# An attention and feed-forward layer on eight cores: dummy matmuls at the start, norms moved, the identity folded into Wt, the last sums on VectorE

### What does this kernel compute?

```python
x = hidden_states                       # (8, 4096, 1024) f32, one of the 8 per core
xn = (x - mean(x)) / sqrt(var(x) + 1e-5)

# s: additive attention on xn, 16 heads of 64
mixed_q, mixed_k = xn @ Wq + bq, xn @ Wk + bk
q_w = softmax(((mixed_q @ Wqa + bqa) / 8), axis=sequence)
pooled_q = sum over the sequence of q_w * mixed_q          # one vector of 1024
mixed_qk = mixed_k * pooled_q
k_w = softmax(((mixed_qk @ Wka + bka) / 8), axis=sequence)
pooled_k = sum over the sequence of k_w * mixed_qk         # one vector of 1024
s = (pooled_k * mixed_q) @ Wt + bt + mixed_q

# g: gate from the feed-forward part
y = square(relu(xn @ W_fc.T)) @ W_proj.T                   # 1024 -> 4096 -> 1024
mem = 0
for 5 steps: mem = 0.9 * mem + y - (mem > 1); spk = (mem > 1) of the new mem
g = silu(sum(spk) / 5)
out = x + s * g
```

### What was edited?

- Ahead of the transposes TensorE makes 80 matmuls of ones by ones into a bank that is overwritten later. The identity and three small loads are issued by ScalarE ahead of the opening barrier, and the clearing of semaphores there is shared by three engines in place of four.
- The norms of block 2 (tiles 4, 5) come three hidden tiles earlier, and so do its transposes. The statistics of tiles 6 and 7 and the norm of tile 6 move into the first pass (hidden tiles 28, 30, 31); only the norm of tile 7 is behind it. The transposes of block 3 come behind three of `first_ymm`'s products, not ahead of or behind all four.
- The one that adds Wq: VectorE adds the identity to the diagonal blocks of the scaled Wt, and the two matmuls with the identity in each of the 32 units go. The constant row's parts are made as columns (16 matmuls of one column in place of eight of 256 and four of 128), bt and bq are added by VectorE, which makes diagonals of the columns, and TensorE spreads them by ones.
- At the end VectorE makes the sum of tile 30 too, by halves in another order, and the four stores go in that order.

```diff
--- before.py
+++ after.py
@@ -77,11 +77,12 @@
 WQ_AT = {64: (0, 3), 68: (3, 6), 72: (6, 8)}
 WK_AT = {WK0 + 3 * i: 8 + i for i in range(8)}
 
-BN1_AT = {22: 4, 23: 5}
-NORM1_AT = {25: 4, 26: 5}
-TR1_AT = {28 + cp: (2, cp) for cp in range(4)}
+BN1_AT = {19: 4, 20: 5, 28: 6, 30: 7}
+NORM1_AT = {22: 4, 23: 5, 31: 6}
+TR1_AT = {25 + cp: (2, cp) for cp in range(4)}
 
 NSPLIT = 4
+NWARM = 80
 
 FIRST_ORDER = (2, 3, 0, 1)
 SPIKE1_AT = {G0 + 2 + i + i // 2: i for i in range(20)}
@@ -99,8 +100,8 @@
             + [f"lp{i}" for i in range(6)]
             + ["st_cnt0", "st_cnt1", "xf0", "xf1", "cr0", "cr1", "lx0", "lx1", "so0", "so1", "sot"])
 ENG_SEMS = ["wcast", "bias", "bn", "rstd", "norm", "tr", "trev", "trev_d", "xcp", "wqc", "qsc", "qsev", "ksc", "ksev", "pool",
-            "hmm", "relu", "sqr", "ymm", "y0", "yev_a", "yev_d", "spk", "pkw", "mmu", "mev", "cbm", "cbev", "pet", "dvt", "act",
-            "crow", "ind", "csum", "tsilu", "tmul", "tadd_d", "tadd_p", "fmm", "fsum", "fsilu", "fmul", "fadd"]
+            "hmm", "relu", "sqr", "ymm", "y0", "yev_a", "yev_d", "spk", "pkw", "pkh", "ccol", "cdg", "mmu", "mev", "cbm", "cbev", "pet", "dvt", "act",
+            "crow", "ind", "csum", "tsilu", "tmul", "tadd", "fmm", "fsum", "fsilu", "fmul", "fadd"]
 
 
 def counts(names):
@@ -172,8 +173,15 @@
         for gt in range(4):
             nc.sync.dma_start((X if gt < 2 else YS)[:, (gt % 2) * 1024:(gt % 2) * 1024 + 1024],
                               x_d[gt * 128:(gt + 1) * 128, :]).then_inc(sem[first[gt]], 16)
+        for n in ("li", "lc"):
+            nc.scalar.sem_clear(sem[n])
+            first.append(n)
+        nc.scalar.dma_start(I128[:], I128_d.ap()).then_inc(sem["li"], 16)
+        nc.scalar.dma_start(SMF[:, 32:56], bcol_d.ap()).then_inc(sem["lc"], 16)
+        nc.scalar.dma_start(CNT[:].bitcast(F32)[:, 0:256], Wa_d.ap()).then_inc(sem["lc"], 16)
+        nc.scalar.dma_start(CNT[:].bitcast(F32)[0:1, 256:288], ba_d.ap()).then_inc(sem["lc"], 16)
         for i, n in enumerate([n for n in DMA_SEMS + ENG_SEMS if n not in first]):
-            (nc.tensor, nc.scalar, nc.vector, nc.gpsimd)[i % 4].sem_clear(sem[n])
+            (nc.tensor, nc.gpsimd, nc.vector)[i % 3].sem_clear(sem[n])
         nc.all_engine_barrier()
         block = e(nc.Block())
 
@@ -198,7 +206,8 @@
         S3 = SC[:].rearrange("p (t h) -> p t h", h=H)
         SHT = SC[:].rearrange("p (t h) -> p h t", h=H)
 
-        CROW = XSB[0:1, 0:1024]
+        CCOL = PQ
+        CDG = SC[:].bitcast(BF16)
         CB = XS[:]
         FT = HR[:, 6144:8192].bitcast(F32)
 
@@ -383,14 +392,10 @@
                     load_final(sp, t)
             for t in range(30, NT):
                 load_final(sp, t)
-            for nh in range(2):
-                sp.wait_ge(sem["tadd_p"], 1)
-                sp.dma_start(out_d[30 * 128:31 * 128, nh * 512:(nh + 1) * 512],
-                             x_slot(30)[:, nh * 512:(nh + 1) * 512]).then_inc(sem["sot"], 16)
-            for nh in range(2):
-                sp.wait_ge(sem["tadd_d"], nh + 1)
-                sp.dma_start(out_d[31 * 128:32 * 128, nh * 512:(nh + 1) * 512],
-                             x_slot(31)[:, nh * 512:(nh + 1) * 512]).then_inc(sem["sot"], 16)
+            for i, (t, nh) in enumerate(((30, 0), (31, 0), (30, 1), (31, 1))):
+                sp.wait_ge(sem["tadd"], i + 1)
+                sp.dma_start(out_d[t * 128:(t + 1) * 128, nh * 512:(nh + 1) * 512],
+                             x_slot(t)[:, nh * 512:(nh + 1) * 512]).then_inc(sem["sot"], 16)
             sp.wait_ge(sem["sot"], 64)
 
         def load_final(sp, t):
@@ -480,9 +485,6 @@
                     cnt_store(b - 1, (j - 16) // 10)
                 if g - 1 in FINAL_AT and FINAL_AT[g - 1] % 2 == 1 and FINAL_AT[g - 1] < 60:
                     out_store(FINAL_AT[g - 1] // 2)
-            po.wait_ge(sem["tmul"], 2)
-            po.wait_ge(sem["xf0"], 16 * (NT // 2))
-            po.tensor_tensor(x_slot(30), x_slot(30), gate(30), ALU.add).then_inc(sem["tadd_p"], 1)
             po.wait_ge(sem["so0"], 16 * (NT // 2 - 1))
             po.wait_ge(sem["so1"], 16 * (NT // 2 - 1))
 
@@ -674,24 +676,21 @@
                 if u >= 2:
                     pe.wait_ge(sem["mev"], u - 1)
                 pk = pkw_slot(eb)
+                if i == 0:
+                    pe.wait_ge(sem["pkh"], 2 * (eb + 1))
                 if i < 8:
                     o = PS[6 + u % 2][:, 0:256]
                     for fc in range(CH):
                         w = fc * 1024 + i * 128
-                        pe.matmul(o, HR[:, w:w + 128], pk[:, fc * 256:(fc + 1) * 256], start=(fc == 0), stop=False)
+                        ins = pe.matmul(o, HR[:, w:w + 128], pk[:, fc * 256:(fc + 1) * 256], start=(fc == 0),
+                                        stop=(fc == 7))
+                else:
+
                     for e2 in range(2):
-                        w = (2 * eb + e2) * 1024 + i * 128
-                        ins = pe.matmul(o[:, e2 * 128:(e2 + 1) * 128], HR[:, w:w + 128], I128[:],
-                                        start=False, stop=(e2 == 1))
-                else:
-                    o = PS[6 + u % 2][0:1, 0:256]
-                    for fc in range(CH):
-                        pe.matmul(o, BCB[:, fc:fc + 1], pk[:, fc * 256:(fc + 1) * 256], start=(fc == 0), stop=False)
-                    for e2 in range(2):
-                        for bc in (0, 16):
-                            col = bc + 2 * eb + e2
-                            ins = pe.matmul(o[:, e2 * 128:(e2 + 1) * 128], BCB[:, col:col + 1], I128[:],
-                                            start=False, stop=(e2 == 1 and bc == 16))
+                        for fc in range(CH):
+                            ins = pe.matmul(PS[6 + u % 2][:, e2:e2 + 1],
+                                            pk[:, fc * 256 + e2 * 128:fc * 256 + (e2 + 1) * 128], BCB[:, fc:fc + 1],
+                                            start=(fc == 0), stop=(fc == 7))
                 ins.then_inc(sem["mmu"], 1)
 
             def final(k):
@@ -727,11 +726,18 @@
                             ins.then_inc(sem["csum"], 1)
 
             def bias_row():
+                pe.wait_ge(sem["cdg"], 8)
                 pe.wait_ge(sem["mev"], 36)
-                for nh in range(2):
-                    pe.matmul(PS[6 + nh][:], ONES[0:1, :], CROW[:, nh * 512:(nh + 1) * 512],
-                              start=True, stop=True).then_inc(sem["cbm"], 1)
-
+                for c in range(CH):
+                    ins = pe.matmul(PS[6 + c // 4][:, (c % 4) * 128:(c % 4) * 128 + 128], ONES[:],
+                                    CDG[:, c * 128:(c + 1) * 128], start=True, stop=True)
+                    if c % 4 == 3:
+                        ins.then_inc(sem["cbm"], 1)
+
+
+            pe.wait_ge(sem["bias"], 2)
+            for _ in range(NWARM):
+                pe.matmul(PS[5][:, 0:128], ONES[:], ONES[:], start=True, stop=True)
             pe.wait_ge(sem["li"], 16)
             for m in range(2):
                 for cp in range(4):
@@ -742,9 +748,10 @@
                 if j in TR1_AT:
                     transposes(*TR1_AT[j])
             for j in range(NSPLIT):
+                if j == NSPLIT - 1:
+                    for cp in range(4):
+                        transposes(3, cp)
                 first_ymm(j, (0, 1))
-            for cp in range(4):
-                transposes(3, cp)
             for j in range(NSPLIT):
                 first_ymm(j, (2, 3))
             for j in range(NSPLIT, NJ):
@@ -876,7 +883,7 @@
                     ac.copy(HR[:, 8192 + i * 1024 + eb * 256:8192 + i * 1024 + (eb + 1) * 256],
                             PS[6 + u % 2][:, 0:256]).then_inc(sem["mev"], 1)
                 else:
-                    ac.copy(CROW[:, eb * 256:(eb + 1) * 256], PS[6 + u % 2][0:1, 0:256]).then_inc(sem["mev"], 1)
+                    ac.copy(CCOL[:, 2 * eb:2 * eb + 2], PS[6 + u % 2][:, 0:2]).then_inc(sem["mev"], 1)
 
             def bias_row_out():
                 ac.wait_ge(sem["cbm"], 2)
@@ -896,10 +903,6 @@
                     ac.wait_ge(sem["fadd"], t - 1)
                 ac.activation(gate(t), src, AF.Silu, scale=0.2).then_inc(sem["fsilu"], 1)
 
-            ac.dma_start(I128[:], I128_d.ap()).then_inc(sem["li"], 16)
-            ac.dma_start(BCOL, bcol_d.ap()).then_inc(sem["lc"], 16)
-            ac.dma_start(CNTF[:, 0:256], Wa_d.ap()).then_inc(sem["lc"], 16)
-            ac.dma_start(CNTF[0:1, 256:288], ba_d.ap()).then_inc(sem["lc"], 16)
             ac.wait_ge(sem["bias"], 1)
             rstd(0)
             rstd(1)
@@ -921,9 +924,6 @@
                     rstd(BN1_AT[j - 1])
                 if j - 1 in TR1_AT:
                     tr_evac(*TR1_AT[j - 1])
-            tr_evac(2, 3)
-            rstd(6)
-            rstd(7)
             tr_evac(3, 0)
             tr_evac(3, 2)
 
@@ -1120,8 +1120,31 @@
                         ve.wait_ge(sem["dvt"], DVT["k_pk"])
                     if eb >= 2:
```

(70 more changed lines are left out.)

### What does the profiler show before the change?

The page is one execution under the profiler, slowest core; times in us unless marked ns, Lnnn a source line. Parts: engine busy times, 40 slices in busy tenths (PEclk is TensorE's granted clock), DMA queues, the critical chain, the costliest instruction groups (busy, mean ns, idle before and its releaser), DMA issues.

```text
span 1134.4 us, 24076 instructions; the slowest of 8 cores (1129.3 to 1134.4 us)
## 1 busy us (share of the span) xinstructions
PE 1100.6 (97%) x8354; PEld 708.9 (62%) x8354; DVE 624.3 (55%) x1061; ACT 301.8 (27%) x713; POOL 137.4 (12%) x165
## 2 busy tenths in 40 slices
PE   4998999999999999999999999999999999999997
PEld 2443466667777667667667667776555555556663
DVE  3581087685758443544444362443776677783645
ACT  2330022434343311222121222323222222222311
POOL 3665240121000000000000000000000000000000
PEclk9999999999999999999999999999999999999999
DMA  8998761665543546324656421104466556552011
GB/s 283 325 340 279 263 193 61 213 228 188 171 153 127 131 140 172 59 70 136 151 142 167 77 81 70 57 10 130 159 198 217 181 186 207 183 186 75 1 57 56
DMA packets 55335, 173.71 MB, mean 153 GB/s; under 512 B 6578, under 2 KB 6706, under 8 KB 54706
## 3 DMA queue, kind: packets, MB, share of 16 engines
q1 hardware_dynamic: 40320, 124.27, 35.3%
q0 software_dynamic: 9856, 30.94, 9.2%
q10 hardware_dynamic: 5042, 16.96, 3.8%
HBM read 135.97 MB, written 40.37 MB: 155 GB/s over the span
## 4 chain that ended last, share of the span: by engine, by line
PE 95%; DVE 3%; issue 1%; ACT 1%; DMA 1%; DVEq 0%; SPq 0%; ACTq 0%
PE PS L579 34%; PE PS L567 34%; PE PS L710 10%; PE PS L547 5%; PE PS L534 3%; PE PS L681 2%; PE PS L505 1%; PE PS L606 1%; PE PS L651 1%; DVE SMF L988 1%; PE PS L525 1%; DMA X<-x 1%; PE PS L724 0%; PE PS L689 0%; ACT RBH L918 0%
## 5 line engine op out<-in xcount | busy, mean ns | idle before, releaser
L567 PE MATMUL PS<-XNF,AB 128*128 128x256 bf16 x3584 | 464.0, 273 | 0.0
L579 PE MATMUL PS<-AB,RBH 128*128 128x512 bf16 x1792 | 460.1, 379 | 0.1
L567 PEld LDWEIGHTS PS<-XNF,AB 128*128 128x128 bf16 x3584 | 350.5, 98 | 134.3
L1191 DVE TENSOR_TENSOR RBH<-RBH 128x256 bf16<-128x256 f32 x448 | 197.6, 442 | 363.7 <-ACT RBH L946 359.9
L946 ACT ACTIVATE RBH<-PS 128x256 f32<-128x256 f32 x448 | 172.2, 385 | 652.6 <-PE PS L567 638.6
L579 PEld LDWEIGHTS PS<-AB,RBH 128*128 128x128 bf16 x1792 | 161.8, 97 | 129.2 <-issue 4.1
L1056 DVE SCALAR_TENSOR_TENSOR CNT<-YS,CNT 128x1024 bf16<-128x1024 f32 x104 | 126.6, 1218 | 0.0
L710 PE MATMUL PS<-HR 128*128 128x512 bf16 x512 | 120.6, 379 | 0.0
L710 PEld LDWEIGHTS PS<-HR 128*128 128x128 bf16 x512 | 50.1, 98 | 47.6
L427 POOL DMA_DIRECT2D cnt_scratch<-CNT x22 | 12.0, 546 | 454.4 <-DVE CNT L1056 454.4
L547 PE MATMUL PS<-AB,HR 128*128 128x512 bf16 x256 | 57.4, 387 | 2.2 <-ACT X L827 1.1
(11 more groups left out here) (147 smaller groups left out, 621.6 us busy)
## 6 DMA issues: line engine op xcount, KB each, us to landing
X<-x SPq DMA_DIRECT2D x60, 512.0 KB, 4.6
AB<-Wfc SPq DMA_DIRECT2D x32, 512.0 KB, 12.2
out<-X POOLq DMA_DIRECT2D x30, 512.0 KB, 2.9
AB<-Wproj SPq DMA_DIRECT2D x26, 512.0 KB, 10.9
HR<-xn_scratch SPq DMA_DIRECT2D x16, 512.0 KB, 6.0
xtm_scratch<-XT ACTq DMA_DIRECT2D x13, 512.0 KB, 4.2
cnt_scratch<-CNT POOLq DMA_DIRECT2D x26, 256.0 KB, 3.2
HR<-cnt_scratch SPq DMA_DIRECT2D x26, 256.0 KB, 5.6
```

Source lines behind the costliest of these rows:

```text
L567: ins = pe.matmul(PS[4 + j % 2][:, 0:256], fc_cols(j, c), xnf(b)[:, c * 256:(c + 1) * 256], start=(c == 0), stop=(c == 7))
L579: ins = pe.matmul(PS[2 * t + nh][:], h2[:, t * 128:(t + 1) * 128], AB2[:, j * 1024 + nh * 512:j * 1024 + (nh + 1) * 512], start=(j == 0), ...
L1191: ve.tensor_mul(h2_slot(g), rr, rr).then_inc(sem["sqr"], 1)
```

### What were the times without the change?

| | before |
|---|---|
| times of three runs, us | 1137.48, 1211.76, 1291.43 |
| profiled execution, us | 1136.04 |
| span of the slowest core in it | 1134.4 |
| mean granted clock of the cores in it | 0.996 to 0.998 |
| PE busy | 1100.6 us, 97% |
| weight loads (PEld) | 708.9 us, 62% |
| VectorE (DVE) | 624.3 us, 55% |
| ScalarE (ACT) | 301.8 us, 27% |
| GpSimd (POOL) | 137.4 us, 12% |
| chain that ended last | PE 95%, DVE 3% |

### What happened to the run time?

Change in run time: -1.1%.

The changed kernel takes 1125.93 us (1124.97 to 1126.21) against 1137.05 to 1137.48 us before, undisturbed executions on both sides here and below. The ratio is 0.9886, with a 95% interval of 0.9871 to 0.9902: faster by 1.1%, some 11 us between the times. The forecast was 1127 us.

A forecast was written before the change was run, and what follows sets the result against it. PE, busy 97% of the span, was taken to bound the kernel, so only its idle or slow stretches and columns counted. Terms 2 + 4 + 4 - 0.5 + 0.7, about 10 us off 1137.5, gave 1127 us; range 1119 to 1135.

The forecast's parts named there:

- the constant row as columns: Building of M: making the bias as columns was called about even, apart from its diagonals.
- VectorE's sums: Kernel's end: one sum took 1.69 us beside GpSimd's, the other 0.69; gain 0.7 us.
- Start: Kernel's start: work ahead of the transposes raises the clock earlier, with an earlier identity; gain 0.5 to 3.5, say 2 us.
- even odds: Start: the chance given to the clock holding although PE still idles around both blocks of transposes.
- The earlier identity: Start: PE begins when the identity lands, at 13.46 us; landing it earlier brings perhaps 0.5 us.
- The mechanism named as the risk: Start: PE idles around both blocks of transposes, and such idle time let the clock fall in the middle stage.
- Middle: Between the two passes: of 4.8 us idle and 1.9 us lost to the clock, gain 4 us.
- M: Building of M: identity matmuls gone, about 4.2 us; bias columns about even; diagonals may cost 0.5 us.
- The 64 matmuls with the identity: Building of M: removing them is worth about 4.2 us, since sixteen of that shape run in 1.05 us.
- The diagonals: Building of M: the diagonals of the bias columns may make PE wait 0.5 us.
- End: Kernel's end: VectorE's sum no longer runs beside GpSimd's, 0.69 against 1.69 us; gain 0.7 us.
- The way to a slower kernel: Opening and first pass: longer clearing and small loads delay x and weights, the clock falls anyway: about 1140 us; slower 0.03.

### Why the sum was right and its parts wrong

The main cause of the 11 us is the building of M: 6.0 us of it, shown by undoing that part alone, which brought the stretch from 98.99 back to 105.06 us, its length before. The second is the end, 2.7 us, and most of its cause is one that the prediction did not have.

Three steps of the prediction failed. It expected TensorE to get back the idle and slow time at the start and between the two first passes, 6 of its 10 us; the traces show 0.9 us there, because the clock fell again and TensorE waited for VectorE at other places. It put the constant row as columns at nothing, without a reason; the four units made so brought 3.5 us. And it took VectorE's sums for what sets the end; that was GpSimd's closing drain, and the end gave 2.7 us in place of 0.7. The predicted 1127 us came out by luck: the terms that were too large and those that were too small cancelled.

- **Start: 2 us predicted, -0.4 measured in the stages.** The prediction gave the clock even odds of holding through TensorE's idle time around the transposes. It did not hold: the dummies raised it (16 transposes in 1.05 us, 1.86 before), TensorE then idled 3.19 us, and the granted clock was at 0.5, 1.2 GHz, when the first group began; its loads were 0.43 us apart, just as without dummies. The earlier identity, put at 0.5 us, gained nothing either: the transposes began at 14.38 us, released by VectorE's norm, where they had begun at 13.46, when the identity landed. With dummies in the gaps too the clock stayed at 1.0 and the first group took 7.07 in place of 8.55 us, but 1.0 us was all that reached the first hidden tile, since TensorE then waited for the casts of the weights. The mechanism named as the risk was right; as a term of the stage it should have been near 0. Timed on one chip, the kernel without the dummies took 1.3 us more (1127.78 against 1126.49), with no overlap among four executions of each, though its first hidden tile came only 0.2 us later. Part of that time lies outside the cores' spans, where the kernel before has no such excess, so that part does not explain the gain; what it is stays open.

- **Middle: 4 us predicted, 1.3 measured, none of it shown to come from the move of the norms.** The prediction counted 4.8 us of idle time between the passes and 1.9 us of lower clock as lost, left some 2.5 us of that for VectorE's last norm and the evacuations, and took the pass ahead of it to keep its length. In the mean of the cores the idle time fell from 4.4 to 3.2 us only; the clock still fell, in six of eight cores against five before; and inside the pass TensorE now waits 1.25 us for VectorE's norms at the earlier transposes. With the norms' places of before the pass took 49.92 us, with the moved norms 51.31; the way from its end to the main pass took 62.02 and 60.63. The rest of the 1.3 us appears with the old places of the norms as well. It may be the draw of the clock: in the kernel before, the way to the main pass took 60.3 to 60.7 us in the three cores whose clock held and 62.7 to 64.3 in the five others.

- **M: about 3.5 us predicted (4 for the identity, columns even, 0.5 lost to the diagonals), 6.0 measured.** Three sizes were off. The 64 matmuls with the identity cost 0.056 us each, 3.6 us in all; the prediction's 4.2, rounded to 4 in its sum, was taken from 16 transposes in 1.05 us, a duration from the first start to the last end, which holds one latency of some 0.15 us. The columns, called about even, are the term that failed: 16 of them go by in 0.41 us, 0.025 each, against 1.19 us for the unit as a row, and the unit's entry is 0.1 us shorter. Four such units are worth 3.5 us. The diagonals cost 1.1 us in place of 0.5: TensorE stood at the spread until VectorE had made all eight, 1.39 us of work behind a product and a small sum. 3.6 + 3.5 - 1.1 = 6.0. With the row put back alone, and Wq left in the scaled Wt, the stretch grew by 2.1 us, so the columns with their diagonals are a gain and not a loss. The Trainium skill's page "TensorE: Matmul & The Clock Gate", section "Back-to-back issue gap", gives matmuls of 1 to 64 columns an issue floor of about 25 ns; the trace agrees, 25 ns each, with a load of 128 columns ahead of every one.

- **End: 0.7 us predicted, 2.7 measured.** The step that failed is the choice of what ended last. The prediction held that only TensorE's time counts, and read the end from VectorE's sums, one of which took 1.69 us beside GpSimd's and 0.69 now; that did come true, but moved VectorE's last sum from 2.4 to 2.2 us behind TensorE's end only. The span ended with GpSimd's closing drain: 6.6 us behind its sum, at 1134.2 us, when the stores had landed at 1132.6. Moving the sum to VectorE took that drain off the end. Shown by putting a memset of 0.10 us on GpSimd near the end of the changed kernel: the last stretch went from 4.57 to 7.75 us, with VectorE's sums as they were and the drain ending 3.2 us behind the stores. In the kernel before that is 1.6 us of the 2.7; the rest is VectorE's 0.25 and the stores', the last of which lands 2.1 us behind the last sum in place of 3.0. That the stores gain because the four are now spread over 3.7 us and not sent within 2 was not tried.

- **The way to a slower kernel: loads of x and the weights delayed by the longer opening, and a clock that falls anyway, about 1140 us.** Both halves happened and cost little. The opening barrier came 0.95 us later (VectorE's first memset at 5.37 against 4.42 us), the first group began 0.5 us later, the clock fell; the first hidden tile started 0.4 us later than before. From there TensorE's own work set the pace.

### What carries over to other kernels?

Price a matmul by the distance between starts, and a narrow one by a narrow row: here a stack of products with one wide weight and one column each went by at 0.025 us apiece, although the record of each load is 0.096 us long. Keep GpSimd out of the last microseconds, however small its part (0.10 us of work cost 3.2 us), and look for what releases the end of the program among the records that no table of work counts. Work moved from a gap into a stage in which TensorE waits for the same engine was not gained. Waking the clock helped here only when TensorE stayed busy until the work came, and then the next wait, for the weights, took part of it back.

### What did the hardware show that was not expected?

- GpSimd's closing drain takes 6.6 us: 6588 ns where GpSimd had last waited for a store, the same behind a memset of 0.10 us, and it ended 6.6 us behind a sum of 2.34 us during which it began. VectorE's took 0.70 us, SyncE's 7 ns. The Trainium skill's page "VectorE: DVE Perf Modes", section "The DRAIN you can't avoid", puts the boilerplate drains of the preamble and postamble at about 12 ns on all five engines; the closing drains here carry a line of the kernel itself, no run shows whether they are of that kind, and GpSimd's and VectorE's are far longer.
- Sixteen matmuls of one column, each with its own 128 x 128 weights, take 0.41 us: 0.025 us each, where one of 128 columns with such a load takes 0.056 (two more of them make a unit of M 0.11 us longer) and one of 256 takes 0.109 (the eight of a unit 0.87).
